# Fp8 attention: the input's work in other steps and ahead of the early sums, own and context projections in turn

**Trace summary.** How to read it: one execution, slowest core, us unless ns; L and a number is a source line. 1 busy time by engine, 2 the same in 40 slices (tenths; PEclk the granted TensorE clock), 3 DMA queues, 4 the chain that set the end, 5 groups by cost and what they waited for, 6 DMA issues and landing times. The chain is left out here.

```text
span 2264.7 us, 41312 instructions
## 1 busy us (share of the span) xinstructions
PE 1916.5 (85%) x12949; PEld 1186.2 (52%) x12949; DVE 1714.2 (76%) x4078; ACT 1370.8 (61%) x3527; POOL 1004.7 (44%) x1285
## 2 busy tenths in 40 slices
PE   6999889999679999999999998599378666888888
PEld 3444355666356666666666666466144234333334
DVE  4899758465578989989989888566687676888855
ACT  0777621343168888888888787233166665577743
POOL 4444200443375666655566543432774343343210
PEclk7999869999899999999999999699599878799979
DMA  5677420688230000000010000542798311677610
GB/s 148 149 182 180 126 91 1 204 245 260 71 62 19 17 20 22 20 20 22 17 20 20 12 4 4 207 146 71 198 249 226 109 38 26 147 190 187 148 35 38
DMA packets 258373, 223.66 MB, mean 99 GB/s; under 512 B 36607, under 2 KB 237970, under 8 KB 257906
## 3 DMA queue, kind: packets, MB, share of 16 engines
q1 hardware_dynamic: 234866, 179.26, 29.2%
q0 software_dynamic: 12240, 32.39, 5.6%
q10 hardware_dynamic: 11056, 9.38, 1.3%
HBM read 142.50 MB, written 79.32 MB: 98 GB/s over the span
## 5 line engine op out<-in xcount | busy, mean ns | idle before, releaser
L3603 POOL TENSOR_TENSOR f_hr<-f_hr,half_pow 128x4 f32<-128x4 f32 x192 | 214.0, 1115 | 159.3 <-DVE f_hr L3423 157.7
L966 ACT ACTIVATE a_PT<-bank 128x512 f32<-128x512 f32 x384 | 214.0, 603 | 87.3 <-PE bank L720 80.6
L852 DVE TENSOR_REDUCE a_nm<-bank 128x2 f32<-128x512 f32 x384 | 242.8, 684 | 26.2 <-PE bank L713 22.2
L3516 ACT ACTIVATE f_Pm<-bank,f_nmax 128x128 f32<-128x128 f32 x512 | 182.1, 378 | 95.7 <-DVE f_nmax L3438 95.4
L713 PE MATMUL bank<-a_stack_k,a_stack_q 57*128 57x256 bf16 (+1 forms) x768 | 164.0, 298 | 84.9 <-DVE a_nm L852 46.6
L3304 PE MATMUL bank<-f_cut_w,f_zc 128*128 128x512 f16 x768 | 201.2, 386 | 13.9 <-DVE f_raw L3433 7.6
L3597 POOL TENSOR_TENSOR f_Pm<-f_Pm,f_rs 128x512 f32<-128x512 f32 x128 | 137.5, 1074 | 150.3 <-DVE f_rs L3443 150.3
L3423 DVE TENSOR_REDUCE f_hr<-f_sq 128x4 f32<-128x516 f32 x192 | 132.2, 689 | 84.7 <-ACT f_sq L3551 83.7
L966 ACT ACTIVATE f_cut_w<-bank 128x512 f32<-128x512 f32 x256 | 141.6, 600 | 51.1 <-PE bank L720 41.4
L852 DVE TENSOR_REDUCE spare<-bank 128x2 f32<-128x512 f32 x256 | 162.2, 681 | 7.7 <-PE bank L713 6.3
L720 PE MATMUL bank<-a_stack_q,a_stack_k 60*128 60x256 bf16 (+1 forms) x768 | 157.5, 290 | 4.3 <-ACT a_PT L966 4.1
(11 more groups left out here) (419 smaller groups left out, 4948.9 us busy)
## 6 DMA issues: line engine op xcount, KB each, us to landing
o<-a_sums SPq DMA_DIRECT2D x32, 512.0 KB
cut<-a_parts SPq DMA_DIRECT2D x64, 192.0 KB
cut<-a_parts SPq DMA_DIRECT2D x96, 128.0 KB
m_w<-in_w SPq DMA_DIRECT2D x32, 368.0 KB
moe_out<-m_oe ACTq DMA_DIRECT2D x32, 256.0 KB
cut<-spare SPq DMA_DIRECT2D x32, 192.0 KB, 3.5
cut<-spare SPq DMA_DIRECT2D x48, 128.0 KB, 2.7
spare<-cut SPq DMA_DIRECT2D x32, 192.0 KB, 3.6
```

What stands on the lines that cost most here:

```text
L852: v.tensor_reduce(self.nm[:, g % 2, :, at % self.J, at // self.J], self.k.bank[h % 3][:, :].rearrange("p (n m) -> p n m", n=2), AX.X, ALU. ...
L966: a.activation(self.PT[:, h % 8, :, :].rearrange("p m n -> p (m n)"), self.k.bank[3 + h % 3][:, :], ACT.Exp).then_inc(self.a_exp.sem, 1)
L3516: x = a.activation(self.Pm[:, i, j * P:(j + 1) * P], ps[:, j * P:(j + 1) * P], ACT.Exp, bias=self.nmax[:, i, j:j + 1], accum_out=self.rs[: ...
L3603: g.tensor_tensor(f, f, self.k.half_pow[:, 0:self.HPB], ALU.pow).then_inc(self.g_hr.sem, 1)
```

**Old kernel.**

| what | value |
| --- | --- |
| time, median of 3 runs | 2248.9 us (2239.4 to 2255.8) |
| profiled execution, own time | 2266.5 us |
| its span | 2264.7 us |
| mean granted TensorE clock | 0.912 of full speed |
| busy: PE, DVE, ACT, POOL | 85%, 76%, 61%, 44% |
| first and last product of the rounded input | 614.9 and 1377.1 us |

**Task.**

```python
# x: (16, 128, 256), ctx: (16, 128, 256); g = 8 groups, 2 heads each, d = 128
y_pairs = ob[buf_idx] * w_s[:, None]               # layer before: six experts' rows per token
x = x + y (+ shared)
...
ln_out = _ln(_layernorm(x), ln_w, ln_b)
def _div_clamp_fp8(x, scale):
    y = jnp.clip(x / scale, -448, 448).astype(bfloat16).astype(float32)
    return _fp8_roundtrip(y)
q  = _ln(fp8_linear(ln_out, wq,  q_in_scale))      # 16 heads: n = 0..3, four heads each
k  = _ln(fp8_linear(ln_out, wk,  k_in_scale))      # 8 heads:  n = 0..1
v  =     fp8_linear(ln_out, wv,  v_in_scale)
qx = _ln(fp8_linear(ln_out, wqx, qx_in_scale))
kx, vx = split(ctx @ w_kv_x.T); kx = _ln(kx)
core, xout = _gqa(q, k, v), _gqa(qx, kx, vx)
catq = _div_clamp_fp8(concat(core, xout), proj_smooth)
x = x + (catq @ wproj.T) * (proj_in_scale * proj_w_scale)
```

**Patch.**

`prepare` moves up in VectorE's step: from the end to between the reciprocal of the row sums and the sums of squares of the early heads. The clip of the input and its rounding become two functions, done in two steps that follow one another. The steps of gathers, additions, moments, normalisation, transpose and scaling move relative to the batch, by 1 to 5 steps ahead; the additions now sit in four steps (1, 2, 2 and 1 of them) in place of six. The pipeline begins at step -20 in place of -15. In `MADE` own and context parts change places: v 1 with vx 0, and k 1 with kx 0.

```diff
--- before.py
+++ after.py
@@ -3080,19 +3080,20 @@
 
 
 
-    HPB, NSQ, NRAW, NHR, NCB, PRE, FIRST = BANK // HD1, 2, 3, 4, 5, 8, -15
+    HPB, NSQ, NRAW, NHR, NCB, PRE, FIRST = BANK // HD1, 2, 3, 4, 5, 8, -20
     NU = 8 * B
 
     GRID = 24.0
     MADE = {0: [("qx", 3, 8, 2), ("v", 0, 8, 0), ("o", 0, 16, 1)], 1: [("q", 0, 1, 0), ("k", 0, 1, 1)],
-            2: [("q", 1, 2, 2), ("v", 1, 10, 0), ("o", 1, 18, 1)], 3: [("q", 2, 3, 0), ("k", 1, 3, 1)],
-            4: [("q", 3, 4, 2), ("vx", 0, 12, 0), ("o", 2, 20, 1)], 5: [("qx", 0, 5, 0), ("kx", 0, 5, 1)],
+            2: [("q", 1, 2, 2), ("vx", 0, 10, 0), ("o", 1, 18, 1)], 3: [("q", 2, 3, 0), ("kx", 0, 3, 1)],
+            4: [("q", 3, 4, 2), ("v", 1, 12, 0), ("o", 2, 20, 1)], 5: [("qx", 0, 5, 0), ("k", 1, 5, 1)],
             6: [("qx", 1, 6, 2), ("vx", 1, 14, 0), ("o", 3, 22, 1)], 7: [("qx", 2, 7, 0), ("kx", 1, 7, 1)]}
     BEFORE = {-10: [("kx", 0, 0), ("kx", 1, 1)], -9: [("vx", 0, 2), ("vx", 1, 0)]}
     PJ = list(range(2, 10))
     KIND = {"q": 0, "qx": 1, "k": 2, "v": 3}
     SQUARES = {"q": 0, "qx": 1, "k": 2, "kx": 3}
-    GATHERED, ADDED, MOMENTS, SECOND, SHIFTED, TURNED, SCALED, CLIPPED = -23, -20, -14, -13, -12, -11, -10, -9
+    GATHERED, ADDED = [-28, -27, -26, -25, -24, -23], [-23, -22, -22, -21, -21, -20]
+    MOMENTS, SECOND, SHIFTED, TURNED, SCALED, CLIPPED, ROUNDED = -16, -15, -13, -12, -11, -10, -9
 
     def __init__(self, k, combine, fp8):
         self.k, self.combine, self.fp8 = k, combine, fp8
@@ -3336,13 +3337,13 @@
             next(rounding, None)
             if self.on(u - 2):
                 self.sums(v, u - 2)
+            self.prepare(v, w)
             for x in self.early(w):
                 self.head_squares(v, x)
             next(rounding, None)
             for x in late:
                 self.scale_heads(v, x)
             next(rounding, None)
-            self.prepare(v, w)
 
     def prepare(self, v, w):
 
@@ -3371,10 +3372,13 @@
         if b is not None:
             self.scale_z(v, b)
         for j in range(TOP_K):
-            b = self.batch(w, self.ADDED + j)
+            b = self.batch(w, self.ADDED[j])
             if b is not None:
                 self.combine.add(v, self.rows, b, j)
         b = self.batch(w, self.CLIPPED)
+        if b is not None:
+            self.clip_z(v, b)
+        b = self.batch(w, self.ROUNDED)
         if b is not None:
             self.round_z(v, b)
 
@@ -3397,14 +3401,19 @@
                                             ALU.mult, ALU.min))
         self.z_scaled = at
 
-    def round_z(self, v, b):
-        c = self.k.dve
-        zb, zm, zs = (x.rearrange("p j c t -> p (j c t)") for x in (self.zc[:, b % 2], self.zm[:, :, :, :], self.zs[:, :, :, :]))
+    def of_z(self, b):
+        return [x.rearrange("p j c t -> p (j c t)") for x in (self.zc[:, b % 2], self.zm[:, :, :, :], self.zs[:, :, :, :])]
+
+    def clip_z(self, v, b):
+        c, (zb, zm, _) = self.k.dve, self.of_z(b)
         c.after(self.z_scaled)
         c.mark(v.tensor_scalar(zb, zb, -FP8_MAX, None, ALU.max))
         c.after()
-        c.mark(v.tensor_scalar(zm.bitcast(U16), zb.bitcast(U16), 0x7F80, None, ALU.bitwise_and))
-        c.after()
+        self.z_clipped = c.mark(v.tensor_scalar(zm.bitcast(U16), zb.bitcast(U16), 0x7F80, None, ALU.bitwise_and))
+
+    def round_z(self, v, b):
+        c, (zb, zm, zs) = self.k.dve, self.of_z(b)
+        c.after(self.z_clipped)
         c.mark(v.tensor_scalar(zm, zm, 2.0 ** -6, self.GRID, ALU.max, ALU.mult))
         c.after()
         c.mark(v.tensor_tensor(zs, zb, zm, ALU.add))
@@ -3573,7 +3582,7 @@
             for x in self.early(w):
                 self.head_factors(g, x)
             for j in range(TOP_K):
-                b = self.batch(w, self.GATHERED + j)
+                b = self.batch(w, self.GATHERED[j])
                 if b is not None:
                     self.combine.gather(g, self.rows, b, j)
             if w in self.PJ:
```

**Estimate beforehand.** It took TensorE and VectorE, neither full, to hold each other up through lumps in the attention stage. From 2248.9 us it took 22 us gained less some 2 for the start, 20 us net: 2229 us, range 2203 to 2252.

**After the run.** Faster: a run takes 1.2% less time than it did.

The changed kernel takes 2223.6 us (median of 6 runs, 2214.8 to 2231.1) against 2253.6 us of the kernel before, measured beside it: ratio 0.9876, 95% interval 0.9841 to 0.9910, so 1.2% faster. The profiled execution has a span of 2229.2 us (2264.7 before).

What follows compares the result with a forecast made beforehand.

Steps and rivals of the forecast that it cites:

- the bound named: In the fp8 attention stage, TensorE (42.6 us busy of 45.6 a batch) and VectorE (41.7) hold each other up through lumps.
- The likelier outcome: Whole kernel: a time within 1% of the kernel before, chance 0.49; faster by over 1% had 0.43, slower 0.08.
- the gain of 1.4 us a batch: Attention stage: a little under half of the idle time goes, 1.4 us a batch, 22 us in sixteen batches.
- a room of 3.0 us: Attention stage: all idle time gone would give 45.6 - 42.6 = 3.0 us a batch, 48 us in sixteen.
- 2 for the start: Start of the stage: five more steps of gathers and earlier second-batch gathers cost some 2 us, priced by no row.
- Filling VectorE's wait: Ahead of the early sums: the input's work goes where VectorE waited for ScalarE's squares, 4.3 us a batch.
- Letting own and context products take turns: TensorE's steps: alternating context products (1.88 us) and own ones (1.03) helps make step lengths nearly even; no separate gain given.
- The strongest way to the other side: Even steps: input's work delays late scaled heads, each of four outputs a batch waits some 0.3 us longer, 19 us total.
- the forecast of 2268 us: Whole kernel if the outputs' longer waits cost 19 us and nothing is gained elsewhere: 2268 us.

**Why the prediction was right in its result, and where its steps were not.**

**The main cause.** The kernel became 1.2% faster because the input's work was spread over the steps. With the old steps put back, and the two other parts kept, the kernel took 2259.3 us, ratio 1.0017 to the kernel before; with the spreading alone it reached 0.9867, and the stage fell by 18.8 of the 29.6 us. The rest needed a second part, and either of the other two brought it: the stage took 791.1 us without the place in front, 792.5 without the new order of the products, 792.6 with both. Before, the eight steps of a batch took from 4.5 to 8.3 us, the two with the input's scaling and rounding 8.3 and 7.2; in the changed kernel they take 5.2 to 6.2. In the uneven steps TensorE waited for the scaled heads that come last: 26.6 us in a stretch of 455 before, 14.5 with the spreading alone.

**The direction, and the bound named, held.** The forecast was that VectorE and TensorE hold each other up through lumps, at the output product. The change removes no instruction and shortened the batch from 48.5 to 46.5 us. The forecast time, 2229 us, is 5 us above the measured 2223.6, but that closeness is in part luck: it was counted from 2248.9 us, and the kernel before took 2253.6 beside the changed one. The gain itself was forecast as 20 us and measured 27.9 by the ratio (1.24% of 2248.9) and 29.6 in the stage. The likelier outcome was said to be within 1% (0.49); what came, faster by over 1%, had 0.43.

**The term of the sum that was mis-sized** is the gain of 1.4 us a batch. It measured 2.0 us in the middle of the stage. It was a little under half of a room of 3.0 us, and the room came from taking 45.6 us for the length of a batch; the clips of the input, one a batch, are 48.5 us apart. With the right length the room was 48.5 less TensorE's work of 44.7 (419.12 / 455 x 48.5), 3.8 us and not 3.0, and half of it is what was gained. So the sum, 22 us gained less 2 for the start, measured 32.8 less 2.9, less 0.3 at the end.

**Filling VectorE's wait failed as a source of time.** The forecast counted on the input's work being put ahead of the early sums, "where VectorE waited anyway". That wait, 41.3 us in a stretch of 455, did vanish. But with the work put back at the end of the step the kernel was not slower: 2219.0 us, ratio 0.9837, a batch of 46.5 us. In front, the input's work runs just when GpSimd divides, and some of its operations are held: an addition of 0.69 us takes 1.41, and VectorE's work grows from 43.7 to 45.8 us a batch. The wait was filled with waiting of another name, which the profile counts as busy. With GpSimd's division cut to one column of each head, all else the same, the addition took 0.69 us again and the kernel 2194.4 us.

The Trainium skill, page "SBUF — State Buffer", section "Who interferes with whom", has the rule: a VectorE instruction with two inputs in SBUF contends with a GpSimd instruction that reads SBUF, over a port pair that it calls an exclusive lock. The trace agrees: the addition with two SBUF inputs, 0.69 us long when nothing runs beside it, began 0.26 us after GpSimd's division and ended 0.55 us after it. The same section says that `tensor_reduce` never contends on trn2; here the sums of squares took 690 ns in the mean before and 678 in the changed kernel, though a division ran beside 39 of the 117 of the changed kernel.

**Letting own and context products take turns was worth nothing beside the rest.** With the old table of products alone put back, the kernel took 2231.3 us, ratio 0.9879 against 0.9876, and a batch 46.5 us. In the changed kernel VectorE is 98.6% busy, which fits: evening TensorE's steps has little to give there. It is not nothing in itself: with the input's work at the end of the step, where VectorE still has idle time, a batch takes 46.5 us with the turns and 47.5 without them, the stage 791.1 and 803.4.

**The strongest way to the other side was real.** The named danger was that the input's work would delay the last scaled heads and with them each of the four output products of a batch by 0.3 us. Without the spreading, TensorE's wait in front of the output product rose from 26.6 to 41.2 us in a stretch of 455, and the new place and the turns together gained nothing. In the changed kernel it is 20.0 us, against 7.1 with the work at the end of the step; that is 12.9 us over 9.8 batches of four outputs, 0.33 us each, close to the 0.3 forecast. What the forecast of 2268 us lacked is what the spreading gains.

What stays open: the new place was not tried alone on the kernel before, nor the turns, only both together; why either of them brings the last third of the gain once the work is spread was not separated; and how much of the 2.7 us that a batch fell with the division cut short comes from GpSimd's shorter chain was not separated.

**What to carry to other kernels.**

In a pipeline whose steps tie two nearly full engines together, even out the work of each step before anything else: work moved or divided so that all steps are alike gained 1.0 us of 48.5 a batch alone, and the two other rearrangements together gained nothing until it was done. An engine's idle time ahead of a wait is worth filling only if what fills it does not collide there: look at the mean time of the moved operations after the move, since a held operation counts as busy. Take a period from two occurrences of an instruction that comes once in it, not from the look of a timeline.

**What the runs showed of the hardware that was not expected.**

A VectorE addition of two bf16 tiles in SBUF (128x1024) took 0.69 us alone and 1.41 us when it began 0.26 us after a GpSimd product of 1.12 us; its neighbour with the same shapes just behind took 0.69. The moved `scalar_tensor_tensor` on `f_z` went from 0.48 to 1.15 us in the same way.

GpSimd's gathers hold an operation too, and one with a single source: the mask `f_cm` (bf16 read as uint16, 128x512) took 0.28 us by itself and 0.52 to 0.54 us in all 30 cases in which a gather of 1.1 us was running when it began. Its mean rose from 282 to 371 ns because the new order puts the two side by side, and it stayed there when GpSimd's division was cut.

GpSimd's power held neither mask nor addition, though it is as long (1.12 us for four elements a partition, where a product over four elements took 0.26). The addition `f_cs` of two SBUF tiles took 0.41 to 0.42 us in all 39 cases of the changed kernel with a power alone beside it, and in all 83 with the division cut short; in the 39 cases with a division beside it as well, it took 0.66 to 1.20 us.
